# Attention with a ring of three PSUM banks for exponentials and rows of maxima, one bank for the sums, and the weighing one step behind

**Profile.** How to read it: one execution, slowest core, us unless ns; L and a number is a source line. 1 busy time by engine, 2 the same in 40 slices (tenths; PEclk the granted TensorE clock), 3 DMA queues, 4 the chain that set the end, 5 groups by cost and what they waited for, 6 DMA issues and landing times. The chain is left out here.

```text
span 1325.1 us, 17676 instructions
## 1 busy us (share of the span) xinstructions
PE 1156.1 (87%) x6640; PEld 375.0 (28%) x6640; DVE 829.0 (63%) x976; ACT 755.4 (57%) x1384; POOL 246.8 (19%) x195
## 2 busy tenths in 40 slices
PE   5599978888888888888888888887899999999998
PEld 2244421111111111111111111111344444444444
DVE  6563668888888888888888888882251241241241
ACT  2444337888888878878888888888330130130220
POOL 1452241341212202311212112123240000000000
PEclk9799979999999999999999999999899999999999
DMA  7144431250321322311311403201512002001000
GB/s 232 64 122 132 122 104 42 65 153 17 90 80 36 95 57 57 90 49 49 108 39 51 119 17 90 76 15 41 176 46 80 16 9 70 16 27 59 9 0 32
DMA packets 63649, 91.16 MB, mean 69 GB/s; under 512 B 24880, under 2 KB 33360, under 8 KB 63584
## 3 DMA queue, kind: packets, MB, share of 16 engines
q1 hardware_dynamic: 55600, 64.57, 15.9%
q0 software_dynamic: 6176, 25.37, 6.7%
q10 hardware_dynamic: 1808, 0.35, 0.2%
HBM read 64.25 MB, written 25.75 MB: 68 GB/s over the span
## 5 line engine op out<-in xcount | busy, mean ns | idle before, releaser
L115 DVE TENSOR_REDUCE negmax<-psM 128x1 f32<-128x1024 f32 x512 | 611.3, 1220 | 115.0 <-PE psM L106 111.8
L791 ACT ACTIVATE probs<-psE 128x512 f32<-128x512 f32 x976 | 528.0, 595 | 124.6 <-PE psE L900 122.1
L900 PE MATMUL psE<-qa,ka 50*128 50x512 f16 x976 | 340.8, 386 | 118.4 <-ACT probs L791 111.6
L106 PE MATMUL psM<-ka,qa 48*128 48x512 f16 x1024 | 302.5, 382 | 2.6 <-DVE negmax L115 2.6
L909 PE MATMUL psV<-probs,va 128*17 128x512 f32 x2048 | 273.5, 601 | 9.7 <-ACT probs L791 9.7
L900 PEld LDWEIGHTS psE<-qa,ka 50*128 50x128 f16 x976 | 79.3, 93 | 531.4 <-ACT probs L791 491.0
L1030 ACT ACTIVATE gated<-psG,sc 128x512 f32<-128x512 f32 (+1 forms) x44 | 30.2, 686 | 214.4 <-PE psU L1102 214.4
L1102 PE MATMUL psG<-xT,wgu 128*128 (+1 forms) x528 | 122.5, 382 | 1.8 <-DVEq L1044 1.8
L1102 PE MATMUL psU<-xT,wgu 128*128 (+1 forms) x528 | 121.1, 379 | 0.0
L1114 PE MATMUL psD<-wd,hT 128*128 128x512 f16 (+1 forms) x528 | 115.3, 379 | 0.0
L1051 DVE SCALAR_TENSOR_TENSOR h<-psU,sc,gated 128x512 f32<-128x512 f32 (+1 forms) x44 | 33.0, 750 | 114.5 <-ACT gated L1030 114.5
(11 more groups left out here) (104 smaller groups left out, 748.2 us busy)
## 6 DMA issues: line engine op xcount, KB each, us to landing
qk_dram<-parts SPq DMA_DIRECT2D x32, 256.0 KB, 2.1
sums_dram<-pv_out SPq DMA_DIRECT2D x32, 256.0 KB, 2.4
qa<-qk_dram SPq DMA_DIRECT2D x96, 64.0 KB, 2.3
ka<-qk_dram SPq DMA_DIRECT2D x96, 64.0 KB, 2.3
qw<-in_L_ffn_qweight_gu POOLq DMA_DIRECT2D x8, 688.0 KB, 5.5
v_dram<-vst SPq DMA_DIRECT2D x16, 272.0 KB, 3.8
va<-v_dram SPq DMA_DIRECT2D x16, 272.0 KB, 2.9
xin<-in_L_attn_x SPq DMA_DIRECT2D x4, 1024.0 KB, 9.8
```

Source lines behind the costliest of these rows:

```text
L106: ins = nc.tensor.matmul(t["psM"][:, r % 2, h * BANK:(h + 1) * BANK], qa[row:row + SPLIT, par, pair, q0:q0 + P], ka[row:row + SPLIT, par, ...
L115: nc.vector.tensor_reduce(t["negmax"][:, (r // PASS) % 2, r % PASS:r % PASS + 1], t["psM"][:, r % 2], axis=AX.X, op=ALU.max, negate=True). ...
L791: nc.scalar.activation(probs[:, s % 2, i], bank(spare, i), ACT.Exp, scale=HD ** -0.5).then_inc(exp_done, 1)
L900: nc.tensor.matmul(bank(spare, i), ka[row:row + AUG, par, pair, s * P:(s + 1) * P], qa[row:row + AUG, par, pair, half * BANK:(half + 1) * ...
```

**Old kernel.**

- time, median of 3 runs (lowest to highest): 1337.36 us (1334.23 to 1338.47)
- profiled execution: its own time, its span: 1327.05 us, 1325.1 us
- mean granted TensorE clock: 0.987 of full speed
- TensorE busy (matmul): 1156.1 us, 87%
- VectorE busy: 829.0 us, 63%
- ScalarE busy: 755.4 us, 57%
- first to last weighing: 195.3 to 934.0 us of the span

**Task.**

```python
xn = _layernorm(x)
x = x + attn(xn, qkvw, qkvb, ow, ob) + ffn(xn, qweight_gu, ..., g_idx_down)

# attn
scores = einsum('bhqd,bhkd->bhqk', q, k) * scale
probs = softmax(scores, axis=-1)
ctx = einsum('bhqk,bhkd->bhqd', probs, v)
return ctx @ attn_ow + attn_ob

# ffn: weights are sc[g] * (wq - (zq[g] + 1)), wq and zq packed in 4 bits
inter = einsum('bsh,hf->bsf', x, w_gu)
h = silu(gate) * up
return einsum('bsf,fh->bsh', h, w_d)
```

**Change tried.** psE gets a third bank, and its three banks are used in turn by the shifted scores and, once per unit, by the rows of maxima, which lay in psV before; the order is counted by slots. psV shrinks from two banks to one, so the first weighing of a unit waits until the sums of the unit before are copied out. TensorE weighs step k - 1 where it weighed step k, and probs has three buffers in place of two. A shifted score matmul waits for the release three slots back; before it was two. In the last 13 steps before, the four banks of psM were used for the exponentials; these steps use the ring now. The copy of the rows stands between the second and the third exponential of its step.

```diff
+RING = 3
+STEPS = UNITS * KTS
+ROWS_AT = 4
...
+def rows_slot(u):
+
+    return HG * ((u - 1) * KTS + ROWS_AT + 1) + 2 + u - 1
+
+
+def exp_slot(k, i):
+
+    before = k - ROWS_AT - 1 - (1 if i < 2 else 0)
+    return HG * k + i + (min(before // KTS + 1, UNITS - 1) if before >= 0 else 0)
...
-        probs = sb("probs", [P, 2, HG, BANK], FP32)
+        probs = sb("probs", [P, 3, HG, BANK], FP32)
...
-        psE = ctx.enter_context(nc.psum_tensor("psE", [P, 2, BANK], FP32))
-        psV = ctx.enter_context(nc.psum_tensor("psV", [P, 2, BANK], FP32))
-        psR = psV[0:HG * MAXROWS]
+        psE = ctx.enter_context(nc.psum_tensor("psE", [P, RING, BANK], FP32))
+        psV = ctx.enter_context(nc.psum_tensor("psV", [P, BANK], FP32))
...
-        def spare_banks(j, s, last):
-            return last and j * PASS + LEAD + 2 * s >= UPB * PASS
...
+            def exps(k, a, b):
+                for i in range(a, b):
                     act.wait_ge(shifted_ready, k * HG + i + 1)
-                    nc.scalar.activation(probs[:, s % 2, i], bank(spare, i), ACT.Exp, scale=HD ** -0.5).then_inc(exp_done, 1)
-
-            def copy_rows(n, j):
-                if not (isinstance(n, int) and n == 0 and j < 2):
-                    act.wait_ge(max_placed[j % 2], n * (UPB // 2 * 16 * HG) + j // 2 * 16 * HG)
-                act.wait_ge(rows_ready, n * UPB + j + 1)
-                nc.scalar.activation(mrows[:, j % 2], psR[:, j % 2], ACT.Copy).then_inc(rows_copied, 1)
+                    nc.scalar.activation(probs[:, k % 3, i], psE[:, exp_slot(k, i) % RING], ACT.Exp, scale=HD ** -0.5).then_inc(ring_free, 1)
+
+            def copy_rows(u):
+                if u >= 2:
+                    act.wait_ge(max_placed[u % 2], u // 2 * 16 * HG)
+                act.wait_ge(rows_ready, u + 1)
+                nc.scalar.activation(mrows[:, u % 2], psE[0:HG * MAXROWS, rows_slot(u) % RING], ACT.Copy).then_inc(ring_free, 1)
...
+            def copy_sums(u):
+                act.wait_ge(pv_done, (u + 1) * KTS)
+                act.wait_ge(pv_stored[u % 2], u // 2 * 16 + 16)
+                nc.scalar.activation(pv_out[:, u % 2], psV[:, :], ACT.Copy).then_inc(pv_copied, 1)
+
+            exps(0, 0, HG)
+            for k in range(STEPS):
+                u, s = divmod(k, KTS)
+                n, now = divmod(k, UPB * KTS)
+                if k + 1 < STEPS:
+                    exps(k + 1, 0, 2)
+                if s == ROWS_AT and u + 1 < UNITS:
+                    copy_rows(u + 1)
+                if k + 1 < STEPS:
+                    exps(k + 1, 2, HG)
+                for e, item, (_, value_at, high_at) in items(n, n == ITERS - 1):
+                    if now in value_at:
+                        centred_value(e, item, value_at.index(now), len(value_at))
+                    if now in high_at:
+                        high_part(e, item, high_at.index(now), len(high_at))
+                if s == 0 and u > 0:
+                    copy_sums(u - 1)
+            copy_sums(UNITS - 1)
...
+            def ring_slot(x):
+                if x >= RING:
+                    pe.wait_ge(ring_free, x - RING + 1)
+                return x % RING
+
+            def unit_rows(u):
+                max_rows(nc, pe, t, u, u % UPB, psE[0:HG * MAXROWS, ring_slot(rows_slot(u))])
+
+            def shifted(k, i):
+                u, s = divmod(k, KTS)
+                par, half = u // QH % 2, u % QH
                 row, pair = TURN[i] % 2 * SIDE, TURN[i] // 2
-
-                pe.wait_ge(exp_done, k * HG + i + (-1 if spare else 1))
-                nc.tensor.matmul(bank(spare, i), ka[row:row + AUG, par, pair, s * P:(s + 1) * P],
+                nc.tensor.matmul(psE[:, ring_slot(exp_slot(k, i))], ka[row:row + AUG, par, pair, s * P:(s + 1) * P],
                                  qa[row:row + AUG, par, pair, half * BANK:(half + 1) * BANK], start=True, stop=True).then_inc(shifted_ready, 1)
 
-            def placed(u2, j):
-                pe.wait_ge(max_placed[j % 2], u2 * (16 * HG) + 16 * HG)
-
-            def weigh(k, j, s):
-                pe.wait_ge(exp_done, k * HG + HG + 2)
+            def placed(u):
+                pe.wait_ge(max_placed[u % 2], u // 2 * (16 * HG) + 16 * HG)
+
+            def weigh(k):
+                u, s = divmod(k, KTS)
+                pe.wait_ge(ring_free, exp_slot(k, HG - 1) + 1)
+                if s == 0 and u > 0:
+                    pe.wait_ge(pv_copied, u)
                 for i in range(HG):
-                    last = nc.tensor.matmul(psV[32 * i:32 * i + VW, j % 2], va[:, (j // QH) % 2, s, i * VW:(i + 1) * VW], probs[:, s % 2, TURN.index(i)],
+                    last = nc.tensor.matmul(psV[32 * i:32 * i + VW], va[:, u // QH % 2, s, i * VW:(i + 1) * VW], probs[:, k % 3, TURN.index(i)],
                                             start=s == 0, stop=s == KTS - 1)
                 last.then_inc(pv_done, 1)
 
-            placed(0, 0)
+            placed(0)
             for i in range(HG):
-                shifted(0, 0, 0, i)
+                shifted(0, i)
             pe.wait_ge(consts_ready, 1)
-
-            def body(n, last):
-                for j in range(UPB):
-                    for s in range(KTS):
-                        k = n * (UPB * KTS) + j * KTS + s
-                        nj, ns = (j, s + 1) if s < KTS - 1 else (j + 1, 0)
-                        end = last and nj == UPB
-                        more = [r for r in range(j * PASS + LEAD + 2 * s, j * PASS + LEAD + 2 * s + 2) if not (last and r >= UPB * PASS)]
-                        if ns == 0 and not end:
-                            placed(n * (UPB // 2) + nj // 2, nj)
-                        spare = spare_banks(j, s, last)
-                        if spare and not spare_banks(*divmod(j * KTS + s - 1, KTS), last):
-                            pe.wait_ge(max_done, UNITS * PASS)
-                        def shift(i):
-                            if not end:
-                                shifted(k + 1, nj, ns, i, spare)
-
-                        shift(0)
-                        if more:
-                            scores(n * (UPB * PASS), n, more[0])
-                        shift(1)
-                        if s == rows_at(j, last) and not (last and j == UPB - 1):
-                            unit_rows(n * UPB + j + 1, j + 1)
-                        weigh(k, j, s)
-                        shift(2)
-                        if more:
-                            scores(n * (UPB * PASS), n, more[1])
-                        shift(3)
-
-            for n in range(ITERS - 1):
-                body(n, False)
-            body(ITERS - 1, True)
+            for k in range(STEPS):
+                u, s = divmod(k, KTS)
+                ahead, r = k + 1 < STEPS, LEAD + 2 * k
+                n0, r0 = r // (UPB * PASS) * (UPB * PASS), r % (UPB * PASS)
+                if s == KTS - 1 and ahead:
+                    placed(u + 1)
+                if ahead:
+                    shifted(k + 1, 0)
+                if r < UNITS * PASS:
+                    max_scores(nc, pe, t, n0, n0 // (UPB * PASS), r0)
+                if ahead:
+                    shifted(k + 1, 1)
+                if s == ROWS_AT and u + 1 < UNITS:
+                    unit_rows(u + 1)
+                if k > 0:
+                    weigh(k - 1)
+                if ahead:
+                    shifted(k + 1, 2)
+                if r < UNITS * PASS:
+                    max_scores(nc, pe, t, n0, n0 // (UPB * PASS), r0 + 1)
+                if ahead:
+                    shifted(k + 1, 3)
+            weigh(STEPS - 1)
```

More of the change, by code:

```diff
@@ L100, in max_scores @@
         pe.wait_ge(t["set_loaded"][par], g0 * SET_LOADS + (unit // UPB + 1) * SET_LOADS)
-    if 0 in halves and (r >= 2 or not isinstance(n0, int)):
+    if 0 in halves and n0 + r >= 2:
         pe.wait_ge(t["max_done"], n0 + r - 1)
@@ L137, in place_max @@
 def place_max(sp, t, u, j):
-    sp.wait_ge(t["rows_copied"], u + 1)
     for i in range(HG):
@@ L234, in stores @@
                     if last and j == TPC - 2:
+                        sp.wait_ge(t["rows_copied"], 1)
                         place_max(sp, t, 0, 0)
@@ L649, in attention @@
         psM = t["psM"]
-        psE = ctx.enter_context(nc.psum_tensor("psE", [P, 2, BANK], FP32))
-        psV = ctx.enter_context(nc.psum_tensor("psV", [P, 2, BANK], FP32))
-        psR = psV[0:HG * MAXROWS]
+        psE = ctx.enter_context(nc.psum_tensor("psE", [P, RING, BANK], FP32))
+        psV = ctx.enter_context(nc.psum_tensor("psV", [P, BANK], FP32))
         consts_ready = sem("a_consts_ready")
         max_done, rows_ready, rows_copied, max_placed = t["max_done"], t["rows_ready"], t["rows_copied"], t["max_placed"]
-        shifted_ready, exp_done, pv_done, pv_copied = sem("shifted_ready"), sem("exp_done"), sem("pv_done"), sem("pv_copied")
+        shifted_ready, ring_free, pv_done, pv_copied = sem("shifted_ready"), sem("ring_free"), sem("pv_done"), sem("pv_copied")
         pv_stored = t["pv_stored"]
```

(36 more changed lines are left out.)

**Effect.** The changed kernel takes 1254.38 us (median of 4 runs, 1248.4 to 1256.68); the kernel before took 1335.8 us beside it (4 runs, 1327.7 to 1338.47).

A forecast was written before the change was run, and what follows sets the result against it. The prediction took a chain between ScalarE and TensorE, not work, to set attention's pace. Against some 2.88 us a step, 2.68 us (2.63 plus 0.05) saves 0.20 us in 243 steps, 48 us: 1289 us, range 1262 to 1318 us.

The forecast's parts named there:

- the chain sets the pace before: Attention's plain step, kernel before: a chain between ScalarE and TensorE, not work, sets 2.86 us, with ScalarE waiting 0.70 us.
- The chain's length after the change: Plain attention step with three banks: the chain holds one exponential, 0.54 us less, so 2.4 us or so.
- The sum for the old chain: Attention with two banks: 1.50 us from second to third score matmul, matmul 0.39 us, two exponentials 1.08 us, together 2.97 us.
- The next limit: Attention steps after the change: VectorE at 2.55 us and ScalarE at 2.45 us on average stand close to the chain.
- the term for the disturbance: Attention: chain, VectorE and ScalarE disturb each other; conversion steps remain near 2.75 us, the average is 2.63 us.
- The single psV bank: First weighing of a unit waits for the sums' copy; TensorE stalls some 0.8 us, ring hides half: 0.05 us a step.
- The last 13 steps without spare banks: End of attention: these steps lose four spare banks but gain the later weighing, no change.
- The way to the slower side: Copy's wait reaches ScalarE and VectorE in full, 1.5 us in 31 units, maxima hold TensorE's queue: about 1350 us; slower 0.06.

**Why the prediction was wrong in size and right in direction.**

**The main cause.** The kernel became 81 us faster because the chain that goes to and fro between ScalarE and TensorE in each attention step became shorter: a plain step (one without a copy or a piece of unpacking in it) fell from 2.86 to 2.38 us, and the average of the 243 steps with row maxima from 2.91 to 2.61 us. The lag below is the weighing of step k - 1 where step k was weighed before. With two PSUM banks, the second shifted score matmul of a step waited for the last exponential of the step before, and the fp32 weighing and the third matmul stood behind it in TensorE's queue. The third bank lets that matmul go one exponential earlier, and the weighing one step behind no longer needs the newest exponential. The third bank brought most: with the weighing put back in its own step (and the copy of the sums moved ahead of its step's exponentials, without which that order would stand still), a plain step took 2.55 us, the average step 2.69 us and the kernel 1271.42 us (ratio 0.9529). With the ring cut to two banks and the rest of the change kept, the plain step was 2.86 us and the kernel slower than before, 1364.29 us (ratio 1.0219), mostly since the single psV bank and the rows of maxima in the ring lengthen two steps of each unit. So the lag is worth something only behind the third bank: 0.17 us in a plain step, 0.08 us on average.

**That the chain sets the pace before: right, and shown.** With a quarter of each row maximum left out, the kernel before took 1328.35 us (ratio 0.9977, interval 0.9938 to 1.0016), and its plain step stayed at 2.87 us. In the changed kernel, with the same cut, the plain step stayed at 2.38 us and TensorE's weight loads stood idle for 0.53 us ahead of the second shifted matmul until an exponential ended, so the chain sets the pace there too, and not TensorE's own work.

**The chain's length after the change: right in its links, and by luck in its size.** One exponential less, 2.4 us or so, was forecast, and 2.38 us is measured. The parts are 1.30 us from the second to the third matmul, 0.42 us from there to the third exponential (420.60 to 421.02), and 0.66 us until that exponential has ended and the second matmul of the next step starts (421.68). The 1.50 us used in the forecast for the first part came from a stretch with a conversion in it; before and after the change, plain steps show 1.30 us. The sum for the old chain, 2.97 us, was too long for the measured 2.86 us, which should have been a warning. The exponential that left the chain was taken as 0.54 us, and the chain became shorter by 0.48 us. The two errors nearly cancel: 2.97 - 0.54 is 2.43 us, where 2.86 - 0.54 would have been 2.32 us.

**The next limit: this is the step that failed.** The forecast put VectorE at 2.55 us a step (two maxima of 1.22 us, with unpacking and splits) and ScalarE at 2.45 us, let both disturb the chain, put steps with a conversion at 2.75 us, and came to 2.63 us on average; the single psV bank made it 2.68 us. Measured over the 243 steps with maxima, the average is 2.61 us, and 2.54 us with the copy of the sums moved so that nothing waits for the psV bank. So the term for the disturbance was too large by 0.09 us a step, 22 us in all. Two errors are in it. The duration in the row is not the spacing: two reductions without a wait take 2.36 us together, so the second starts 1.14 us after the first, and a pair needs some 2.28 us of VectorE's time. And most of the extra work on VectorE and ScalarE falls into the time that both otherwise spend waiting for the chain; only what doesn't fit lengthens the step. ScalarE's smaller pieces of conversion (0.49 us each) leave the step at 2.38 us in the changed kernel:

```profile
410.05 2.11 ACT L785 ACTIVATE probs<-psE 128x512 f32<-128x512 f32 x4
412.05 0.49 ACT L813 ACTIVATE wgu<-wv 128x344 f16<-128x344 f32 x1
412.43 2.11 ACT L785 ACTIVATE probs<-psE 128x512 f32<-128x512 f32 x4
```

With a larger piece (0.67 to 0.71 us) ScalarE has no idle time left, and the step takes 2.47 us (221.96 to 224.43), still far from 2.75 us:

```profile
221.96 2.06 ACT L785 ACTIVATE probs<-psE 128x512 f32<-128x512 f32 x4
223.87 0.71 ACT L804 ACTIVATE wv<-qw,sc 128x344 f32<-128x344 int32 x1
224.43 1.12 ACT L785 ACTIVATE probs<-psE 128x512 f32<-128x512 f32 x2
```

A step with a piece of unpacking on VectorE takes 2.46 us (423.40 to 425.86); with the reductions a quarter shorter the same step takes 2.38 us. That run took 1243.54 us beside 1249.74 us for the changed kernel, so VectorE was the limit in a few steps, worth some 6 us, and not in the plain ones, though it was busy for 188.40 of 200 us.

The rest of the account: 81 us were measured and 48 us forecast. The two profiled executions are 73 us apart, which is what 0.30 us in each of 243 steps gives, and 25 us more than forecast: 22 us by the disturbance that did not come, 7 us because the step before was 2.91 us on average and not 2.88, less 4 us by the psV bank (told below). The other 8 us are the distance of the profiled execution of the kernel before, 1327.05 us, from its median of 1335.8 us. Executions of that kernel ran from 1324.64 us, at a mean granted clock of 0.990, to 1339.89 us, at 0.972; in which part of the kernel the slower ones lose the time stays open.

The Trainium skill, "Perfetto Trace Analysis", section "Identifying the Most-Contended Engine", judges VectorE, ScalarE and GpSimd by occupancy (the share of time spent executing), calls the engine with the highest one the most contended and advises to optimise it first. By that VectorE would be the one to work on here; the run with 150.04 us of VectorE work in the same 200 us shows that this is worth 6 us, 0.5%. The same section says that matmul busy time is a poor measure of how close TensorE is to its limit, and there the trace agrees: TensorE's busy time is 187.41 of 200 us, while the matmuls at 420.60 and 420.61 us run at the same time.

**The single psV bank: right in kind, too small.** The forecast was 0.05 us a step, 0.4 us a unit. TensorE waits 22.3 us for the copy of the sums in 31 units, 0.72 us each. With the copy two exponentials earlier that wait is gone and the kernel takes 1232.79 us (ratio 0.9241); from first to last weighing it takes 644.6 us in place of 663.6 us, so the wait cost 0.61 us a unit, 19 us of the 22.3 us, where the forecast's share was 12 us. The ring hides little of it, because TensorE takes its instructions in order. In the trace of the changed kernel one such wait looks like this:

```profile
427.58 1.05 PE L903 MATMUL psV<-probs,va 128*17 128x512 f32 x8 [0.53 <-ACT pv_out L820]
428.57 0.39 PE L891 MATMUL psE<-qa,ka 50*128 50x512 f16 x1
428.57 0.39 PE L109 MATMUL psM<-ka,qa 48*128 48x512 f16 x1
```

The third shifted matmul and the next scores for a maximum start at 428.57 us, after the weighing that waited; so both ScalarE and VectorE wait with it (0.57 and 0.56 us). The Trainium skill, "TensorE: Matmul & The Clock Gate", section "Step-by-step: what each phase is for", says that matmuls stay in program order and only weight loads are pulled ahead; the trace agrees.

**The last 13 steps without spare banks: nearly right at full clock.** They were forecast to take the same time as before, since they lose the four spare banks that the exponentials used there and gain the later weighing. In a second profiled execution of the changed kernel 24 exponentials of this stretch, with their conversions, run from 841.30 to 856.67 us, 15.37 us; the corresponding 24 of the kernel before run from 916.68 to 932.06 us, 15.38 us. All 13 steps together take 34.7 us before (897.37 to 932.06) and 32.7 us in that second execution (823.97 to 856.67), so no change was forecast and 2 us less came. In the first profiled execution a part of them ran at half the TensorE clock (below), and the 13 took 38.8 us.

**The way to the slower side did not come.** It was that the copy's wait reaches ScalarE and VectorE in full, 1.5 us a unit, and eats the gain (about 1350 us); the wait cost 0.61 us a unit.

**What to carry to other kernels.**

When two engines hand tiles to and fro through a small ring, write the loop down as waits and start-to-start times and take each from a plain step: the step is as long as that loop, not as the sum of an engine's work, wherever the other work fits into the loop's gaps. Here pieces of 0.49 us on ScalarE fitted, and pieces of 0.67 us added 0.1 us to the step. Ask for each in-order queue which instruction stands ahead of the critical one and what it waits for; here the third bank helped by itself, and the lag only once the bank had taken away the wait of the matmul ahead of the weighing. When a buffer is given up to pay for the ring, move its release ahead of the work that doesn't need it: here the copy two exponentials earlier was worth another 19 us.

**What the runs showed of the hardware that was not expected.**

Neighbouring instructions of one engine overlap in the records. A 128x1024 reduction is recorded with 1.22 us, but two take 2.36 us; a 128x512 exponential with 0.60 us, but four take 2.06 us, so they start 0.49 us apart. Sums of recorded durations are too long by this.

The granted TensorE clock fell to half in the last steps of one profiled execution of the changed kernel. Its windows:

```profile
834.00:838.00 4.00, 3.82 (x22) 0.73 (x21) 0.00 (x0) 4.00 (x9) 2.52 (x3) 1.00 0.01 4
838.00:842.00 4.00, 2.65 (x19) 0.57 (x15) 0.00 (x0) 3.10 (x7) 0.00 (x0) 0.99 0.18 66
842.00:846.00 4.00, 3.46 (x13) 0.45 (x13) 0.00 (x0) 2.40 (x6) 0.00 (x0) 0.50 0.00 0
```

Up to 838 us TensorE was busy for 3.82 of 4 us; from 838 to 842 us, with the wait for a copy of the sums in it, 2.65 of 4 us; from 842 us the clock was at 0.50, the 1.2 GHz level. ScalarE's wait in a plain step went from 0.31 to 1.60 us, and the step from 841.62 to 845.29 us took 3.67 us in place of 2.37. In the second profiled execution of the same kernel the clock stayed at 1.00 through the same instructions, and attention, from first to last weighing, took 663.6 us in place of 668.2 us. What decides between the two stays open.
